# Softmax sums by ones products in four column groups, and a reordered prologue, in 8-head attention with routed experts

**Trace summary.** One profiled execution on the slowest core, in us unless ns is written; L12 is line 12 of the kernel. 1 busy time (PEld: TensorE's weight loads), 2 busy tenths in 40 slices (PEclk: granted clock), 3 DMA queues, 4 the chain that ended last, 5 costly groups with the idle time before them and its releaser, 6 DMA issues. The chain is left out here.

```text
span 2391.6 us, 28095 instructions
## 1 busy us (share of the span) xinstructions
PE 1811.8 (76%) x9136; PEld 1153.4 (48%) x9137; DVE 1255.6 (53%) x1798; ACT 804.9 (34%) x1276; POOL 754.0 (32%) x554
## 2 busy tenths in 40 slices
PE   2656788888887589687719993995599797858990
PEld 1515434433333467535506762773344343857880
DVE  5575689998888567546422224554433343531002
ACT  4046333333333345465403333453010121611220
POOL 2210467899887120000001103100121442602215
PEclk9566799999999789899659996997799899558995
DMA  3000000000000000020181111006344685944433
GB/s 109 1 0 31 0 1 1 1 1 1 1 1 1 19 2 1 1 60 8 39 312 31 31 27 59 1 2 235 149 175 175 242 291 199 381 168 151 148 124 110
DMA packets 96932, 196.66 MB, mean 82 GB/s; under 512 B 19014, under 2 KB 59168, under 8 KB 96576
## 3 DMA queue, kind: packets, MB, share of 16 engines
q1 hardware_dynamic: 68704, 121.49, 13.7%
q0 software_dynamic: 21984, 73.55, 10.0%
q10 hardware_dynamic: 6144, 0.31, 0.2%
HBM read 131.61 MB, written 63.70 MB: 82 GB/s over the span
## 5 line engine op out<-in xcount | busy, mean ns | idle before, releaser
L1250 DVE TENSOR_TENSOR total_l0nb<-total_l0nb,probs_l0nb 128x1024 f32<-128x1024 f32 x96 | 187.8, 1957 | 0.8
L1229 DVE TENSOR_REDUCE peak_l0nb<-aux_ps_l0nb 128x2 f32<-128x1024 f32 x128 | 155.6, 1215 | 56.4 <-PE aux_ps_l0nb L1033 56.4
L1169 ACT ACTIVATE probs_l0nb<-st_ps_l0nb 128x1024 f32<-128x1024 f32 x128 | 125.3, 1023 | 167.1 <-PE st_ps_l0nb L1064 167.1
L1077 PE MATMUL out_ps_l0nb<-probs_l0nb,v_l0nb 128*64 128x512 f32 x512 | 144.4, 656 | 17.7 <-issue 17.7
L2678 PE MATMUL y_ps_l_up<-w_up_l3w,xT_l_up 128*128 x312 | 144.1, 606 | 6.8 <-issue 5.3
L2678 PE MATMUL y_ps_l_gate<-w_gate_l3n,xT_l_gate 128*128 x312 | 142.4, 600 | 0.4 <-issue 0.4
L2678 PE MATMUL y_ps_l_down<-w_down_l3n,xT_l_down 128*128 x624 | 142.6, 382 | 0.0
L2353 POOL DMA_INDIRECT xb_l_gate<-xn_scratch,tokengate_l3w x39 | 37.1, 951 | 295.4 <-issue 204.2
L2678 PEld LDWEIGHTS y_ps_l_down<-w_down_l3n,xT_l_down 128*128 128x128 f32 x624 | 116.9, 192 | 14.5
L2353 POOL DMA_INDIRECT xb_l2nb<-xn_scratch,token_l2n x23 | 22.0, 957 | 279.3 <-issue 152.3
L1033 PE MATMUL aux_ps_l0nb<-hi_l0nb 64*128 64x512 f32 x256 | 66.5, 516 | 50.9 <-DVE peak_l0nb L1229 47.1
(11 more groups left out here) (562 smaller groups left out, 4122.1 us busy)
## 6 DMA issues: line engine op xcount, KB each, us to landing
l_y_gate<-yb_l_gate SPq DMA_DIRECT2D x39, 512.0 KB, 3.2
l_y_up<-yb_l_up SPq DMA_DIRECT2D x39, 512.0 KB, 3.9
w_l2n<-L_ffn_w_dram SPq DMA_DIRECT2D x16, 1024.0 KB, 11.3
w_gate_l3n<-L_w_gateT_dram SPq DMA_DIRECT2D x8, 1024.0 KB, 11.9
w_up_l3w<-L_w_upT_dram SPq DMA_DIRECT2D x8, 1024.0 KB, 18.9
l_inter<-w_gate_l3n SPq DMA_DIRECT2D x16, 512.0 KB, 6.4
w_down_l3n<-L_w_downT_dram SPq DMA_DIRECT2D x8, 1024.0 KB, 10.6
l_y_down<-yb_l_down SPq DMA_DIRECT2D x39, 128.0 KB, 1.7
```

Of the source, the lines that this page charges most:

```text
L1077: last = nc.tensor.matmul(out_ps[native(h), n, :], v[:, f % 2, c, h, :], probs[:, p % RING, h, :], start=(c == 0), stop=(c == C - 1))
L1169: nc.scalar.activation(probs[:, p % RING, :, :], st_ps[:, j, :, :], ACT.Exp, scale=DH ** -0.5)\
L1229: nc.vector.tensor_reduce(peak2[:, u % 2, r // 2, r % 2, :], aux_ps[:, :, :], AX.X, ALU.max).then_inc(aux_empty, 1)
L1250: nc.vector.tensor_tensor(total[:, u % 2, :, :], before, probs[:, p % RING, :, :], ALU.add).then_inc(added, 1)
```

**Old kernel.**

| | before |
|---|---|
| time, median of 3 runs | 2388.42 us (2386.03 to 2391.05) |
| the profiled execution's own time | 2393.35 us |
| its span | 2391.6 us |
| mean granted clock of TensorE, share of full | 0.846 |
| busy in the span: TensorE, VectorE, ScalarE, GpSimd | 76%, 53%, 34%, 32% |

**Task.**

```python
q = (x @ Wq).reshape(b, t, h, dh).transpose(0, 2, 1, 3)
k = (x @ Wk).reshape(b, t, h, dh).transpose(0, 2, 1, 3)
gl_v = (x @ Ws).reshape(b, t, h, e)
wv = _topk_mask(gl_v, SEL) * jax.nn.sigmoid(gl_v)
xv = jnp.einsum('btd,edk->btek', x, Wv)
v = jnp.einsum('bthe,btek->bhtk', wv, xv)
scores = jnp.einsum('bhid,bhjd->bhij', q * scale, k)
probs = jax.nn.softmax(scores, axis=-1)
attn = jnp.einsum('bhij,bhjd->bihd', probs, v)
gl_o = (x @ Wd).reshape(b, t, h, e)
mask_o = _topk_mask(gl_o, SEL)
out = jnp.einsum('bthe,bthk,ekd->btd', mask_o, attn, Wo)
```

**Patch.** The additions into `total` are gone. For each group of two steps, four ones products of 32 columns each (two heads, two steps) go to the four column groups of one bank and accumulate over the unit. At the unit's end ScalarE copies values and sums out of PSUM, both are transposed (the sums by products with `select`, which adds the two steps' parts and leaves two columns), and VectorE divides after the turn, with a reciprocal of 128 x 8 in place of 128 x 512. The low parts of all but the first projections go from GpSimd to VectorE, and v is built for two heads in one instruction. In the prologue the logits are computed transposed (80 rows x 512 tokens) and turned back; the first projections come before the expert products, half of the expert products go between the first row maxima, which use two banks, and the second routing comes after them. Lines of the diff that rename or declare are left out.

```diff
-        if k == 0 and u > 0:
-            out.append(("sums", u - 1))
         if k == 0 and n == 0 and f + 1 < F:
             out.append(("project", f + 1, K))
...
+            def row_banks(number):
+                if number < ROWS + EARLY:
+                    return (out_ps if number % 2 else aux_ps), 2
+                return aux_ps, 1
...
-                sp.dma_start(w[:, :, 2 * G:], A["L0_ffn_WvT"].rearrange("(c p) n -> p c n", p=P)).then_inc(w_in, 16)
                 for i, name in enumerate(("Wq", "Wk")):
                     sp.dma_start(wqk[:, i, :, :], A["L0_ffn_" + name].rearrange("(c p) n -> p c n", p=P)).then_inc(qk_in, 16)
+                sp.dma_start(w[:, :, 2 * G:], A["L0_ffn_WvT"].rearrange("(c p) n -> p c n", p=P)).then_inc(wv_in, 16)
...
+                def sums(g):
+                    u, k = divmod(g, PER)
...
+                    for i in range(2):
+                        for h in range(2):
+                            at = (h * 2 + i) * 32
+                            last = nc.tensor.matmul(out_ps[at:at + 32, SUMS, :], S.ones[:, 0:32], probs[:, (2 * g + i) % RING, h, :],
+                                                    start=(k == 0), stop=(k == PER - 1))
+                    last.then_inc(summed, 1)
+                def turn(u):
+                    j = fill("turn", u)
+                    pe.wait_ge(out_evac, u + 1)
+                    pe.wait_ge(sums_evac, u + 1)
+                    for t in range(TH):
+                        nc.tensor.transpose(st_ps[:, j, 0, t * P:(t + 1) * P], outT[:, t * P:(t + 1) * P], S.ident[:])
+                    for t in range(TH):
+                        last = nc.tensor.matmul(st_ps[:, j, 1, t * 2:t * 2 + 2], sumsT[:, t * P:(t + 1) * P], select[:, :],
                                                 start=True, stop=True)
                     last.then_inc(slot_done, 1)
-                def turn(u):
...
+                def experts(t, bank):
                     for c in range(DC):
-                        last = nc.tensor.matmul(st_ps[:, i % 4 // 2, i % 2, cols], S.xnT[:, c, t * P:(t + 1) * P], w[:, c, cols],
+                        last = nc.tensor.matmul(bank[:, 0:VX], S.xnT[:, c, t * P:(t + 1) * P], w[:, c, 2 * G:],
                                                 start=(c == 0), stop=(c == DC - 1))
-                    last.then_inc(gate_done, 1)
-                pe.wait_ge(gate_evac, len(PIECES))
+                    last.then_inc(gx_done, 1)
+                pe.wait_ge(w_in, 32)
+                for i in range(NT // TOKENS):
+                    for c in range(DC):
+                        last = nc.tensor.matmul(st_ps[0:2 * G, i // 2, i % 2, :], w[:, c, 0:2 * G], S.xnT[:, c, i * NMM:(i + 1) * NMM],
+                                                start=(c == 0), stop=(c == DC - 1))
+                    last.then_inc(logit_done, 1)
+                for i in range(NT // TOKENS):
+                    pe.wait_ge(logit_evac, i + 1)
+                    for t in range(TOKENS):
+                        last = nc.tensor.transpose(st_ps[:, i // 2, i % 2, t * 2 * G:(t + 1) * 2 * G],
+                                                   logitsT[0:2 * G, i, t * P:(t + 1) * P], S.ident[0:2 * G, 0:2 * G])
+                    last.then_inc(logit_turned, 1)
+                pe.wait_ge(gate_set, NT // TOKENS)
+                pe.wait_ge(sig_done, NT // TOKENS)
                 pe.wait_ge(qk_in, 32)
                 project(0, K)
                 project(0, Q)
+                pe.wait_ge(wv_in, 16)
+                for t in range(TB):
+                    if t >= 2:
+                        pe.wait_ge(gx_evac, t - 1)
+                    experts(t, out_ps[:, t % 2, :])
+                for i in range(2):
+                    pe.wait_ge(slot_empty[i], 1)
                 for r in range(ROWS):
+                    if r == 1:
+                        pe.wait_ge(gx_evac, TB)
                     rows(r)
+                    if r >= 4:
+                        pe.wait_ge(gx_evac, TB + r - 3)
+                    experts(TB + r, st_ps[:, r % 4 // 2, r % 2, :])
+                rows(ROWS)
+                rows(ROWS + 1)
+                pe.wait_ge(gx_evac, NT)
                 maxima(0)
-                for r in range(EARLY):
-                    rows(ROWS + r)
+                rows(ROWS + 2)
                 pe.wait_ge(one_set, 3)
...
                     values(2 * g)
...
                     values(2 * g + 1)
-                sums(U - 1)
+                    sums(g)
                 turn(U - 1)
...
+                def outputs(u):
+                    act.wait_ge(pv, C * (u + 1))
+                    if u >= 1:
+                        act.wait_ge(slot_done, slot["turn", u - 1] + 1)
+                    nc.scalar.activation(outT[:, :], out_ps[:, VALUES, :], ACT.Copy).then_inc(out_evac, 1)
+                def sums(u):
+                    act.wait_ge(summed, PER * (u + 1))
+                    if u >= 1:
+                        act.wait_ge(slot_done, slot["turn", u - 1] + 1)
+                    nc.scalar.activation(sumsT[:, :], out_ps[:, SUMS, :], ACT.Copy).then_inc(sums_evac, 1)
...
+                def low_part(f, i):
+                    dve.wait_ge(hi_set, 2 * f + 1 + (i == Q))
...
+                    nc.vector.tensor_tensor(lo[:, f % 2, i, :], raw[:, i, :], hi[:, f % 2, i, :], ALU.subtract).then_inc(lo_set, 1)
+                def divide(u):
+                    j = filled(dve, "turn", u)
+                    nc.vector.reciprocal(recip[:, :, :], st_ps[:, j, 1, 0:2 * TH].rearrange("p (t h) -> p t h", h=2)).then_inc(inverted, 1)
+                    dve.wait_ge(inverted, u + 1)
...
+                    nc.vector.tensor_tensor(o[:, u % 2, :, :, :], st_ps[:, j, 0, :].rearrange("p (t h d) -> p t h d", t=TH, h=2),
+                                            recip[:, :, :].unsqueeze(3).to_broadcast([P, TH, 2, DH]), ALU.mult)\
+                        .then_inc(slot_empty[j], 1)
...
+                choose(0, range(2))
+                step.done(nc.vector.tensor_tensor(wv[:, :, :], first, second, ALU.add))
...
                 for r in range(ROWS + EARLY):
                     rows(r)
+                choose(1, range(1))
                 for g in range(GROUPS):
+                    u, k = divmod(g, PER)
+                    f, n = divmod(u, 2)
                     if rows_at(2 * g) is not None:
                         rows(rows_at(2 * g))
-                    add(2 * g)
+                    if g == 1:
+                        choose(1, range(1, 2))
+                        step.done(nc.vector.tensor_tensor(mo[:, :, :], first, second, ALU.add))
                     if rows_at(2 * g + 1) is not None:
                         rows(rows_at(2 * g + 1))
-                    add(2 * g + 1)
...
+                    if k == 1 and u > 0:
+                        divide(u - 1)
+                    if n == 1 and k < 2 and f + 1 < F:
+                        low_part(f + 1, (K, Q)[k])
+                divide(U - 1)
...
-                ROUTED = 2 + 2 * 12 + 1
...
+                ROUTED_WV, ROUTED = 13, 25
+                BUILD = 2 * E - 1
...
+                def build(f, i):
                     pr, b = divmod(f, NB)
-                    h, i = divmod(n, 2 * E - 1)
                     e, add = (0, False) if i == 0 else ((i + 1) // 2, i % 2 == 0)
...
                     if add:
-                        op = nc.gpsimd.tensor_tensor(vh, vh, vtmp[:, :, :], ALU.add)
+                        op = nc.gpsimd.tensor_tensor(vf, vf, vtmp[:, :, :, :], ALU.add)
                     else:
-                        op = nc.gpsimd.tensor_tensor(vtmp[:, :, :] if e else vh, gxv[:, tiles, e, :],
-                                                     wvv[:, tiles, pr * 2 + h:pr * 2 + h + 1, e].to_broadcast([P, TB, DH]), ALU.mult)
+                        op = nc.gpsimd.tensor_tensor(vtmp[:, :, :, :] if e else vf,
+                                                     gxv[:, tiles, e, :].unsqueeze(2).to_broadcast([P, TB, 2, DH]),
+                                                     wvv[:, tiles, pr * 2:pr * 2 + 2, e].unsqueeze(3).to_broadcast([P, TB, 2, DH]), ALU.mult)
...
+                pool.wait_ge(routed, ROUTED_WV)
+                pool.wait_ge(gx_evac, TB)
+                for i in range(BUILD):
+                    build(0, i)
...
```

More of the change, by code:

```diff
@@ L838, in layouts, with route @@
     return a
-def route(nc, step, g, work, rank, groups, experts, k):
+def route(nc, step, g, work, rank, groups, experts, k, choices=None):
     ranked, masks, peak = work
@@ L850, in route @@
     ranks = rank[:, 0:experts].unsqueeze(1).to_broadcast([P, groups, experts])
-    for i in range(k):
+    for i in choices or range(k):
         step.done(nc.vector.tensor_reduce(peak, g, AX.X, ALU.max))
@@ L891, in l0_ffn @@
     EARLY = 3
-    PIECES = [(t, cols) for cols in (slice(0, 2 * G), slice(2 * G, 2 * G + VX)) for t in range(NT)]
+    TOKENS = NMM // P
     Q, K = 0, 1
@@ L930, in l0_ffn @@
             use(*label)
```

(111 more changed lines are left out.)

85 lines of the change are left out of this document (29 added, 56 removed).

**Estimate beforehand.** VectorE was taken to bound the attention before the change and TensorE after it. The loop's 35 us, the prologue's 22 and the end's 2 gave 2388 - 35 - 22 - 2 = 2329 us, range 2296 to 2368.

**Effect.** Run time went down by 2.7%.

The kernel after takes 2322.76 us (median of 4 runs, 2317.68 to 2330.26), the kernel before 2387.49 us in the same rounds; the ratio is 0.9729, with a 95% interval of 0.97 to 0.9758. The profiled execution took 2322.63 us and its span is 2320.9 us, with a mean granted clock of 0.863 (0.846 before).

What follows compares the result with a forecast made beforehand.

Steps and rivals of the forecast that it cites:

- VectorE bounds the loop: Attention between 298 and 788 us: VectorE, busy 428.5 of 490 us against TensorE's 404.7, sets the time before the change.
- Four column groups overlap, half of the values product's time, 72 us: New sums on TensorE: half of 2.26 us for each of 64 groups, 72 us, since records of four groups overlap.
- TensorE becomes the bound, 455 us in place of 490: Attention loop after the change: TensorE takes over as bound and the loop takes 455 us, 35 less than 490.
- gaps of issue (18) come on top: Attention loop: TensorE's issue gaps, 18 us, are added to its predicted busy time of 463 us.
- 25 us of stretch in the records: Attention loop on TensorE: about 25 us by which waiting had stretched the records goes away.
- the turn's small products: Small matmuls of the turn on TensorE: about 8 us of added work.
- 2 us at the end without the last reciprocal: End of the attention: 2 us less because the last reciprocal is gone.
- 22 us in the prologue, since the first values product waits for v: Prologue: values start at 298 because GpSimd builds v late, from 270.4; earlier projections save about 22 us.
- 252 plus 21 to 25: Prologue: first routing and projections end near 252 us, then nine double-sized builds of v take 21 to 25 us.
- The rival to slower: New sums: four different streams don't overlap, 4.5 us per two steps, 216 us more, about 2545 us; slower had chance 0.06.

**Why the prediction was right in its direction and its range, and where it missed.**

The main cause: VectorE's 112 additions of 128x1024 probabilities set the pace of the loop, and the sums now cost TensorE 1.00 us for every two steps instead. With six of seven additions left out of the old kernel, so that its sums lack steps 2 to 7 of each unit, and all other work kept, it took 2314.6 us against 2390.3. With the new sums in two column groups in place of four, so that TensorE works 0.82 us longer for each of 64 groups of steps, the new kernel took 2375.6 us against 2322.8, and most of the gain was gone. The changed prologue gave about 12 us more, read from the profiled executions alone.

- "VectorE bounds the loop": right. VectorE was busy 428.5 of 490 us and TensorE 404.7. TensorE's idle time was said to end on the row maxima and the old sums; left out were 16.4 us before the scores that ended on the 3.35 us reciprocal of a unit's end. With six of seven additions left out that wait was still 18.9 us, so it was no part of the 75.7 us that went. GpSimd, as busy as TensorE before, did not bound the loop either: none of TensorE's waits ended on it, and its busy time fell from 407.6 to 335.6 us in that kernel with the same work. With all of its old work put back into the new kernel, 47 us more, that took 2312.5 us, no longer than without.
- "Four column groups overlap, half of the values product's time, 72 us": right, 68.2 us busy. The values product takes two groups at once; 4 ones products in four groups hold TensorE for 1.00 us, and 4 in two groups for 1.82. The Trainium skill's page "TensorEngine Tiling (Array Packing)", Key Properties, says that tiles of the array operate independently; the trace agrees, with 1.00 us for the four.
- "TensorE becomes the bound, 455 us in place of 490": the bound was right and the term mis-sized. TensorE is busy 430.6 of 434.8 us. The step that failed is "gaps of issue (18) come on top": they went with the additions. Before the values product they are at 0.0 in the new kernel and at 0.5 us in the old one with one addition, and all of TensorE's idle time in the new loop is 4.2 us. The 25 us of stretch in the records were about right: the groups of records that both kernels have sum to 483.2 us before and 459.9 after, 23.3 less. The other 7 us lie in adding busy times of single groups to TensorE's busy time: the new sums (68.2 us) and the turn's small products (15.2, where 8 were reckoned) less the old sums (22.1) make 61.3 us, but records of neighbouring groups overlap, and TensorE's busy time rose by 26 us, where these less the 23.3 make 38 and the prediction had 33. The granted clock in the loop rose from 0.93 to 1.00 with the idle time gone; TensorE had been idle 85 of 490 us before. From first to last values product the loop gave 43.7 us, where 35 were predicted.
- "2 us at the end without the last reciprocal": 10.1 measured. Behind the last values product TensorE had also waited 5.6 us for additions that VectorE still owed; the count took the reciprocal alone. From the last values product to the last turn passed 12.5 us before, 5.7 with one addition for each unit, and 2.4 in the new kernel.
- "22 us in the prologue, since the first values product waits for v": about 12 measured, 10.3 behind the layer's first product and 1.6 ahead of it. The step that failed is the wait. Already in the old kernel v was ready at 292.4 us, 6 us before the first values product: TensorE took row maxima, each held up by VectorE's reduction of the one before, and then scores until 298.4:

```profile
291.10 1.27 POOL L1317 TENSOR_TENSOR v_l0nb<-v_l0nb,vtmp_l0nb 128x512 f32<-128x512 f32 x1
291.14 0.79 PE L1033 MATMUL aux_ps_l0nb<-hi_l0nb 64*128 64x512 f32 x2 [1.32 <-DVE peak_l0nb L1229]
291.73 0.63 PE L1055 MATMUL st_ps_l0nb<-hi_l0nb 64*128 64x512 f32 x2
...
298.40 1.08 PE L1077 MATMUL out_ps_l0nb<-probs_l0nb,v_l0nb 128*64 128x512 f32 x4
```

  In the new kernel the last build of the first v ended at 275.2 us, as reckoned (252 plus 21 to 25; the builds began at 255.5 and took 19.7), but the product started at 285.8: TensorE's order puts a row maximum of the next unit ahead of it, that waited for VectorE, and VectorE was in the first half of the second routing from 274.1 to 283.8 us. TensorE stood idle 4.84 us. Its granted clock was 0.58 from 275 to 280 us, ahead of that idle time, and 0.68 from 285 to 292 us, between its two levels of 1.2 and 2.4 GHz: the next projection took 4.56 us where the one after it took 3.70. With that routing moved into the loop the product started 7.1 us earlier, at 278.7, but the loop grew by 5.5 us, and the kernel took 2319.7 us, no gain that the runs resolve.
- The rival to slower, four streams that don't overlap, 4.5 us for each two steps and 2545 us in all, was refuted by the 1.00 us.
- Not predicted: v built for two heads in one GpSimd instruction costs time. With builds of one head, and nothing else changed, the kernel took 2316.1 us against 2326.2 in the same rounds. Beside GpSimd's builds of 2.3 to 2.8 us, VectorE's routing steps with two inputs in SBUF lasted up to 2.84 us in place of 0.82; next to the shorter ones, at most 1.80. The Trainium skill's page "SBUF — State Buffer", SBUF: two separate sides, says that the port pair the two engines share is an exclusive lock for the whole instruction, taken against a GpSimd operation that reads SBUF by a VectorE operation with two SBUF inputs. The trace agrees: the reductions among the same steps, with one input, stay at 0.81 to 0.82 us, and a two-input step that began at 268.61 us ended at 270.82, with GpSimd's addition (270.79). Between the two profiled executions the prologue differs by 4.1 us, and these waits make it up: 2.0 at that step and 2.2 in the six steps of the routing. The loop differs by 1.9 us; the rest of the 10 us is open.

The errors offset each other: 35 + 22 + 2 = 59 us predicted, 44 + 12 + 10 measured by stretches, and 64.7 by the medians. That 2329 lies so near 2322.8 is in part luck: the loop and its end gave 17 us more than was reckoned, and the prologue 10 less.

**What to carry to other kernels.**

When one engine paces a loop, look at the gaps and the stretched records of the next as effects of its waits: they went with the waits, and the loop came to 434.8 us where adding the old busy time and the old gaps gave 455. A sum over partitions costs little on TensorE if its narrow products fill all column groups at once; the number of groups decides whether the move pays: with two in place of four, some 50 of the 65 us were lost. After such a move, look again at what stands ahead of the engine that now paces: small VectorE work ahead of a reduction that TensorE waits for, and long GpSimd instructions beside it.

**What was not expected of the hardware.**

- Merging two GpSimd instructions into one of twice the size made the kernel slower by 10 us (2326.2 against 2316.1): GpSimd's own saving is small, 1.93 + 2.35 = 4.28 us for a product and an addition of two heads against 2 x (1.06 + 1.27) = 4.66 us in the short form, and VectorE's two-input instructions lasted up to 2.84 us beside the long ones and 1.80 beside the short ones.
- Four ones products of 128x512 float32 in four column groups, each with its own stream, hold TensorE for 1.00 us, and the four products of one projection, with the full 128 columns, for 3.63 us (297.73 to 301.36 us in the kernel after), so the packing is worth 3.6 times. The Trainium skill's page "TensorE: Matmul & The Clock Gate", Part 3: Packing small matmuls, says that products addressed to different tiles of the array run at the same time; the trace agrees.
- An operation of 128x8 elements on VectorE, the combining of the row maxima, took 2.21 us at 268.61 us in the kernel after and 0.22 us in the one with one-head builds. Both times it ended within 0.03 us of the GpSimd instruction beside it (270.79 and 268.04 us), so its size says little of its time.
